# Experts: three sums in DRAM in turn, slot reads at the head of a step, rows asked for five tiles ahead, weights in sixteen slots

### What is the reference?

```python
x = hidden_states.reshape(-1, h)                      # T = 2048 tokens, h = 256
scores = softmax(x @ w_router.T)                      # E = 64 experts
topw, topi = top_k(scores, 6)
combine = zeros((T, E)).at[arange(T)[:, None], topi].add(topw)
routed = sum_e combine[:, e, None] * ((silu(x @ wg[e]) * (x @ wv[e])) @ wo[e])   # F_EXP = 176
out = routed + (silu(x @ swg) * (x @ swv)) @ swo      # shared expert
```

### Which lines change?

`NS = 3` sums in DRAM instead of two, taken in turn by the scatters; the GpSimd loop is unrolled by 24 tiles so that sum, semaphore and buffer are constants. The third sum is zeroed with the second, and the combine stage reads and adds it as well. The row buffers go from 4 to 8, with ScalarE's program asking for a tile's rows five tiles before it copies their transposes instead of two. The weights have 16 slots instead of 8, and the loops of SyncE and TensorE are unrolled by 16. TensorE reads both slot numbers from memory at the head of a step instead of just before the matmuls that use them.

```diff
--- before.py
+++ after.py
@@ -38,7 +38,8 @@
 KF = -(-FE // P)
 WX = KD * 2 * FE + KF * D
 XT = 160
-NW = 8
+NW = 16
+NS = 3
 ZW = 1076
 XW = D + 1 + 2 * TOPK
 FF = 1024
@@ -557,10 +558,11 @@
             for i in range(XT * XW // w):
                 sp.dma_start(slots[:, i * w:(i + 1) * w], zeros[:, :]).then_inc(zero_sem, 16)
 
-            flat_ = sum_dram[1].rearrange("(p r) d -> p (r d)", p=P)
-            for lo in range(0, flat_.shape[1], w):
-                hi = min(lo + w, flat_.shape[1])
-                sp.dma_start(flat_[:, lo:hi], zeros[:, 0:hi - lo]).then_inc(zero_sem, 16)
+            for more in sum_dram[1:]:
+                flat_ = more.rearrange("(p r) d -> p (r d)", p=P)
+                for lo in range(0, flat_.shape[1], w):
+                    hi = min(lo + w, flat_.shape[1])
+                    sp.dma_start(flat_[:, lo:hi], zeros[:, 0:hi - lo]).then_inc(zero_sem, 16)
             sp.dma_start(sum_dram[0][T:T + P, :], zeros[:, 0:D]).then_inc(zero_sem, 16)
 
         @block.tensor
@@ -1292,13 +1294,14 @@
 
 
 
-    NB = 4
+    NB = 8
     YB = 8
+    UP = YB * NS
     with ExitStack() as ctx:
         sb, ps, sem = opener(nc, ctx, "ex")
         ld_w = [sem(f"ld_w{i}") for i in range(NW)]
         ld_x = [sem(f"ld_x{i}") for i in range(NB)]
-        added = [sem(f"added{i}") for i in range(2)]
+        added = [sem(f"added{i}") for i in range(NS)]
         y_free, begun, mine_ok, part_ok, score_ok, none_ok, idx_ok = (
             sem(n) for n in ("y_free", "begun", "mine", "part", "score", "none", "idx"))
         xt_ps, xt_ok, gv_ps, sg_ok, h_ok, ht_ps, ht_ok, y_ps, y_ok, pad_ok = (
@@ -1326,19 +1329,26 @@
             pool.sem_inc(xt_ps, NB)
             pool.memset(h[:, :, FE:KF * P], 0.0).then_inc(pad_ok, 1)
 
-            def add(n, k):
-                if not (isinstance(n, int) and n < 2):
-                    pool.wait_ge(added[k % 2], 8 * (n - k % 2))
+            def add(n, k, turns):
+
+                if not (isinstance(n, int) and n < NS):
+                    pool.wait_ge(added[k % NS], 16 * turns)
                     pool.sem_inc(y_free, 1)
                 pool.wait_ge(y_ok, n + 3)
                 pool.sem_inc(begun, 1)
-                pool.indirect_dma_start(sum_dram[k % 2], bass.IndirectOffsetOnAxis(idx[k][:, 0:1], 0), y[k][:, :], None,
-                                        compute_op=ALU.add).then_inc(added[k % 2], 16)
+                pool.indirect_dma_start(sum_dram[k % NS], bass.IndirectOffsetOnAxis(idx[k % YB][:, 0:1], 0),
+                                        y[k % YB][:, :], None, compute_op=ALU.add).then_inc(added[k % NS], 16)
 
             pool.wait_ge(zero_sem, 16 * n_zero)
-            pipeline(pool, XT, YB, (1, add))
-            for done in added:
-                pool.wait_ge(done, 8 * XT)
+            for n in range(UP):
+                add(n, n, n // NS)
+            with pool.Fori(1, XT // UP) as c:
+                for k in range(UP):
+                    add(UP * c + k, k, YB * c + k // NS)
+            for n in range(XT // UP * UP, XT):
+                add(n, n, n // NS)
+            for i, done in enumerate(added):
+                pool.wait_ge(done, 16 * len(range(i, XT, NS)))
 
         @block.sync
         def _(sp):
@@ -1366,15 +1376,23 @@
                 last.then_inc(ht_ps, 1)
 
             def x_part(n, k):
-                pe.wait_ge(ld_x[k % NB], 4 * (n - k % NB) + 16)
+                pe.wait_ge(ld_x[k % NB], 16 // NB * (n - k % NB) + 16)
                 for c in range(KD):
                     last = pe.transpose(p_x[k % 2][:, c * P:(c + 1) * P], xs[:, k % NB, c * P:(c + 1) * P],
                                         st.c("ident"))
                 last.then_inc(xt_ps, 1)
 
+            at = {}
+
+            def gv_slot(n, k):
+                at["gv"] = slot(pe, n)
+
+            def y_slot(n, k):
+                at["y"] = slot(pe, n)
+
             def gv_part(n, k):
-                w = slot(pe, n)
-                pe.wait_ge(ld_w[k], 2 * (n - k) + 16)
+                w = at["gv"]
+                pe.wait_ge(ld_w[k], 16 // NW * (n - k) + 16)
                 pe.wait_ge(xt_ok, n + 1)
                 for c in range(KD):
                     last = pe.matmul(p_gv[k % 2][:, 0:2 * FE], xt[:, k % 2, c, :],
@@ -1383,7 +1401,7 @@
                 last.then_inc(gv_ps, 1)
 
             def y_part(n, k):
-                w = slot(pe, n)
+                w = at["y"]
                 pe.wait_ge(ht_ok, n + 1)
                 pe.wait_ge(y_ok, n + 1)
                 for c in range(KF):
@@ -1393,7 +1411,7 @@
                                      start=c == 0, stop=c == KF - 1)
                 last.then_inc(y_ps, 1)
 
-            pipeline(pe, XT, NW, (3, h_part), (0, x_part), (1, gv_part), (4, y_part))
+            pipeline(pe, XT, NW, (1, gv_slot), (4, y_slot), (3, h_part), (0, x_part), (1, gv_part), (4, y_part))
 
         @block.scalar
         def _(act):
@@ -1417,7 +1435,7 @@
                 act.activation(ht[:, k % 2], p_h[k % 2][:, 0:KF * P].rearrange("p (c t) -> p c t", c=KF),
                                ACT.Copy).then_inc(ht_ok, 1)
 
-            pipeline(act, XT, NB, (5, take_h), (2, take_x), (0, load), (3, gate))
+            pipeline(act, XT, NB, (8, take_h), (5, take_x), (0, load), (6, gate))
 
         @block.vector
         def _(dve):
@@ -1439,7 +1457,7 @@
 
 
             def match(n, k):
-                dve.wait_ge(ld_x[k % NB], 4 * (n - k % NB) + 16)
+                dve.wait_ge(ld_x[k % NB], 16 // NB * (n - k % NB) + 16)
                 dve.tensor_tensor(mine[:, k, :], xs[:, k % NB, D + 1:D + 1 + TOPK],
                                   st.c("slots")[:, ds(n, 1)].to_broadcast([P, TOPK]), ALU.is_equal).then_inc(mine_ok, 1)
 
@@ -1466,30 +1484,33 @@
     with ExitStack() as ctx:
         sb, ps, sem = opener(nc, ctx, "cb")
         y_ok, stat, agg = (sem(n) for n in ("y", "stat", "agg"))
-        ld = [[sem(f"ld{i}_{b}") for b in range(B)] for i in range(2)]
-        more = sb("more", [P, NT, D])
+        ld = [[sem(f"ld{i}_{b}") for b in range(B)] for i in range(NS)]
+        more = [sb(f"more{i}", [P, NT, D]) for i in range(1, NS)]
         stats = sb("stats", [P, NT, 6])
         block = ctx.enter_context(nc.Block())
 
         @block.sync
         def _(sp):
             for b in range(B):
-                for i, dst in enumerate((yout, more)):
+                for i, dst in enumerate((yout, *more)):
                     sp.dma_start(dst[:, b * TB:(b + 1) * TB, :],
                                  sum_dram[i][b * L:(b + 1) * L, :].rearrange("(t p) d -> p t d", p=P)
                                  ).then_inc(ld[i][b], 16)
-            for i in range(2):
+            for i in range(NS):
                 for b in range(B):
                     sp.wait_ge(ld[i][b], 16)
 
         @block.vector
         def _(dve):
             for b in range(B):
-                for i in range(2):
+                own = slice(b * TB, (b + 1) * TB)
+                dve.wait_ge(ld[0][b], 16)
+                for i in range(1, NS):
                     dve.wait_ge(ld[i][b], 16)
-                own = slice(b * TB, (b + 1) * TB)
-                dve.tensor_tensor(yout[:, own, :], yout[:, own, :], more[:, own, :], ALU.add).then_inc(y_ok, 1)
-                dve.wait_ge(y_ok, b + 1)
+                    if b + i > 1:
+                        dve.wait_ge(y_ok, (NS - 1) * b + i - 1)
+                    dve.tensor_tensor(yout[:, own, :], yout[:, own, :], more[i - 1][:, own, :], ALU.add).then_inc(y_ok, 1)
+                dve.wait_ge(y_ok, (NS - 1) * (b + 1))
                 for n in range(b * TB, (b + 1) * TB):
                     dve.bn_stats(stats[:, n, :], yout[:, n, :]).then_inc(stat, 1)
             dve.wait_ge(stat, NT)
@@ -2128,7 +2149,7 @@
 
     kvb_dram = nc.dram_tensor("kvb_dram", (T, H, KVW), F32, kind="Internal").ap()
     xs_dram = nc.dram_tensor("xs_dram", (XT * P, XW), F32, kind="Internal").ap()
-    sum_dram = [nc.dram_tensor(f"sum{i}_dram", (T + P, D), F32, kind="Internal").ap() for i in range(2)]
+    sum_dram = [nc.dram_tensor(f"sum{i}_dram", (T + P, D), F32, kind="Internal").ap() for i in range(NS)]
     with ExitStack() as ctx:
         def sb(c, name, shape, dt=F32):
             return c.enter_context(nc.sbuf_tensor(name, shape, dt))
@@ -2138,7 +2159,7 @@
         with ExitStack() as until_dispatch:
             zeros = sb(until_dispatch, "zeros", [P, ZW])
             zero_sem = until_dispatch.enter_context(nc.semaphore("slots_zeroed"))
-            n_zero = XT * XW // ZW + -(-(T // P + 1) * D // ZW) + 1
+            n_zero = XT * XW // ZW + (NS - 1) * -(-(T // P + 1) * D // ZW) + 1
             att = sb(until_dispatch, "att", [P, C, NC_ * G])
             with ExitStack() as delta:
                 mkv = sb(delta, "mkv", [P, NC_, G, C + KVW])
```

### Where does the old version spend its time?

The page is one execution under the profiler, slowest core; times in us unless marked ns, Lnnn a source line. Parts: engine busy times, 40 slices in busy tenths (PEclk is TensorE's granted clock), DMA queues, the critical chain, the costliest instruction groups (busy, mean ns, idle before and its releaser), DMA issues. The chain is left out here.

```text
span 1769.2 us, 51701 instructions
## 1 busy us (share of the span) xinstructions
PE 1281.2 (72%) x17016; PEld 889.7 (50%) x17018; DVE 899.9 (51%) x3047; ACT 574.9 (32%) x1508; POOL 613.3 (35%) x684
## 2 busy tenths in 40 slices
PE   4764115796455529999999999158799999389994
PEld 2454115784332216666666677136566666246663
DVE  3463794657782203444444455354455555446664
ACT  3421002433421103333333333034245445333333
POOL 0010002471217743555555566245011111234443
PEclk9855555998657759999999999669599999689997
DMA  2089870000003337888888866500000000100001
GB/s 78 11 117 66 256 304 3 1 0 6 2 24 121 133 106 180 202 204 209 205 197 197 209 116 106 122 19 1 7 2 2 2 2 2 61 12 0 0 0 48
DMA packets 114512, 147.42 MB, mean 83 GB/s; under 512 B 43008, under 2 KB 94464, under 8 KB 114176
## 3 DMA queue, kind: packets, MB, share of 16 engines
q1 hardware_dynamic: 63600, 89.60, 20.3%
q0 software_dynamic: 27648, 34.21, 11.4%
q10 hardware_dynamic: 23184, 22.57, 4.8%
HBM read 138.87 MB, written 67.24 MB: 116 GB/s over the span
## 5 line engine op out<-in xcount | busy, mean ns | idle before, releaser
L1335 POOL DMA_INDIRECT sum_dram<-ex_y,ex_idx x160 | 249.2, 1558 | 217.7 <-DMA sum_dram<-ex_y,ex_idx 147.9
L1380 PE MATMUL ex_p_gv<-ex_w,ex_xt 128*128 x640 | 224.6, 474 | 22.1 <-ACT ex_xt L1407 8.9
L1391 PE MATMUL ex_p_y<-ex_w,ex_ht 128*128 x640 | 165.8, 382 | 0.3 <-issue 0.3
L1380 PEld LDWEIGHTS ex_p_gv<-ex_w,ex_xt 128*128 128x128 f32 x640 | 110.3, 192 | 69.7 <-issue 36.3
L1391 PEld LDWEIGHTS ex_p_y<-ex_w,ex_ht 128*128 128x128 f32 x640 | 119.9, 190 | 46.0 <-issue 12.7
L1767 ACT ACTIVATE at_pt<-at_p_r 128x1024 f32<-128x1024 f32 (+3 forms) x128 | 90.0, 704 | 120.9 <-PE at_p_r L1843 115.5
L1720 POOL TENSOR_SCALAR_AFFINE_SELECT at_pt<-at_pt 128x512 f32<-128x512 f32 x64 | 40.8, 637 | 238.1 <-ACT at_pt L1767 238.1
L1843 PE MATMUL at_p_r<-at_q,ad_kt 32*128 32x128 f32 x1280 | 116.2, 313 | 3.3 <-DVE ad_qa L1739 3.0
L1732 DVE TENSOR_REDUCE at_off<-at_p_r 128x2 f32<-128x768 f32 (+2 forms) x96 | 66.2, 689 | 89.2 <-PE at_p_r L1812 88.8
L1281 POOL DMA_INDIRECT xs_dram<-dp_stg,dp_posu x96 | 92.6, 965 | 49.0 <-issue 24.7
L1843 PEld LDWEIGHTS at_p_r<-at_q,ad_kt 32*128 32x128 f32 x1280 | 91.1, 206 | 27.6 <-issue 16.6
(11 more groups left out here) (262 smaller groups left out, 2674.8 us busy)
## 6 DMA issues: line engine op xcount, KB each, us to landing
ex_w<-in_w_x SPq DMA_DIRECT2D x160, 608.0 KB
xs_dram<-zeros SPq DMA_DIRECT2D x40, 538.0 KB, 7.4
ex_xs<-xs_dram ACTq DMA_DIRECT2D x160, 134.5 KB
kvb_dram<-kvb SPq DMA_DIRECT2D x4, 1088.0 KB
mkv<-kvb_dram SPq DMA_DIRECT2D x64, 68.0 KB
sum_dram<-ex_y,ex_idx POOLq DMA_INDIRECT x160
sum_dram<-zeros SPq DMA_DIRECT2D x4, 538.0 KB, 9.0
x_res<-in_x SPq DMA_DIRECT2D x4, 512.0 KB, 7.1
```

The costliest lines, as they stand in the source:

```text
L1335: pool.indirect_dma_start(sum_dram[k % 2], bass.IndirectOffsetOnAxis(idx[k][:, 0:1], 0), y[k][:, :], None, compute_op=ALU.add).then_inc(ad ...
L1380: last = pe.matmul(p_gv[k % 2][:, 0:2 * FE], xt[:, k % 2, c, :], w_[:, ds(w, 1), c * 2 * FE:(c + 1) * 2 * FE].rearrange("p o f -> p (o f)" ...
L1391: last = pe.matmul(p_y[k % 2][:, 0:D], ht[:, k % 2, c, :], w_[:, ds(w, 1), own].rearrange("p o f -> p (o f)"), start=c == 0, stop=c == KF - 1)
```

### How long did it take before?

| | us |
|---|---|
| runs | 1752.85, 1760.35, 1804.7 (median 1760.35) |
| the profiled execution | 1770.97, span 1769.2 |
| TensorE (PE) busy | 1281.2 (72%) |
| VectorE (DVE) busy | 899.9 (51%) |
| ScalarE (ACT) busy | 574.9 (32%) |
| GpSimd (POOL) busy | 613.3 (35%) |
| DMA | 147.42 MB, mean 83 GB/s |

### What did the forecast say?

The prediction took GpSimd's scatter waits as pacing the expert stage, with TensorE or the DMA engines limiting afterwards. Its terms, -32 (stage) - 7 (lag) + 8 (third sum) = -31 us, gave about 1,729, stated as 1,728 us, range 1,704 to 1,750.

### What happened to the run time?

Slower: a run takes 2.9% more time than it did.

The changed kernel takes 1811.55 us (median of 4 runs, 1803.41 to 1814.27) against 1762.18 us before: ratio 1.0291, 95% interval 1.0233 to 1.0349. It is slower by 2.9%, where 1,728 us was forecast. The profiled execution took 1811.42 us, span 1809.5 us, 40.3 us longer than before. Executions of one kernel fall into a fast state and a slower one with a lower granted clock; the ratios here compare fast runs alone, while a time in us is the median of all runs.

What follows compares the result with a forecast made beforehand.

Steps and rivals of the forecast that it cites:

- GpSimd's wait for earlier scatters paces the stage: Expert stage: GpSimd waits 147.9 us in 78 waits for scatters; with three sums it could issue every 1.9 us.
- rows asked for five tiles ahead and slot numbers read earlier remove TensorE's short waits: Expert stage: earlier row fetches and slot reads remove 31.3 and 12.7 us of issue before TensorE's two weight loads.
- TensorE or the DMA engines remain as limits: Expert stage: once GpSimd stops pacing, what remains is TensorE, busy 45 to 47 of every 50 us, or the DMA engines.
- the stage would shrink by 32 us: Expert stage up to 1,020 us: TensorE's pace would save about 45 us, the DMA share allows about 30; 32 taken.
- The ceiling by DMA share: Expert stage: DMA share raised from a mean of 0.87 to 0.95 allows about 30 us of saving.
- TensorE's pace of 2.48 us a tile: Expert stage, 1,020 to 1,070 us without new weights: 2.48 us a tile, against 2.86 from 820 to 870 us.
- the last scatter's lag gives 7 us: End of expert stage: GpSimd's last scatter starts 10.6 us after VectorE's last result is begun; without the lag, 7 us off.
- the third sum's load and add cost 8 us: Combine: loading two sums takes 15.5 us; a third adds about half of the loading, 8 us.
- its zeroing costs nothing: Zeroing the third sum: four or five DMA issues of 1.25 us, behind VectorE work lasting to 260 us, add nothing.
- The strongest way to the other side: Expert stage: DMA engines already the limit, 2.86 us a tile stays, the third sum's 8 us is left; about 1,764 us.
- longer loop bodies stalling instruction delivery: Unrolled loops: given as an example of the still larger loss needed for slower by over 2%; no size of its own.
- slower by over 2%: Whole kernel: outcome given chance 0.06, against 0.43 for faster by over 2% and 0.51 for within 2%.

### Why was the prediction wrong?

The main cause of the measured 1811.55 us is SyncE's loop. With 16 weight slots it became 16 tiles long, 274 executed instructions in place of 138, and behind each taken branch SyncE stood still for 3.9 to 6.4 us: nine times, 51.1 us. SyncE had no lead to hide it, for its own instructions take 2.7 us a tile and TensorE needs 2.5; so each stall went through to TensorE, with the transfer of the next weights behind it. Shown by isolation: with 8 slots the kernel took 1754.98 us (0.9929 of the kernel before, timed beside it); with 8 slots and only SyncE's loop unrolled by 16 it took 1811.01 us (1.0249); with only TensorE's unrolled by 16 it took 1753.41 us (0.9952). The expert stage is 441.0 us long with 8 slots and 489.4 us in the whole change.

That the stall is a fetch of instructions rests on its coincidence with the instruction queue's packets: 51 of 8 KB in the stage against 2 before, two of them inside every stall, and none from 750 to 1,090 us with only TensorE's loop at 16 tiles. Why in eight stalls the first of the two starts only 2.9 to 3.9 us behind the branch is open.

By points:

- **That GpSimd's wait for earlier scatters paces the stage, and a third sum ends it**: right. The wait fell from 147.9 to 32.4 us, and with 8 slots the third sum was worth 1.5% (1754.98 against 1778.2 us with two sums). But another pace lay just beneath this one, as the next point but one says.
- **That rows asked for five tiles ahead and slot numbers read earlier remove TensorE's short waits, 31.3 and 12.7 us**: half right. With 8 slots and two sums they were 9.5 and 1.2 us. With the third sum added the first came to 27.9 us, up to 2.5 us at a time, and only when SyncE read one word a tile did it end (0.5 us): most of it was then TensorE waiting for SyncE.
- **That TensorE or the DMA engines remain as limits once GpSimd no longer is one**: this is the step that failed. SyncE was left out, and the doubling of its loop was put at nothing in the sum. It does no tensor work, so no busy time is given for it, but the queue's own waits in the kernel before name it: it waited 8.0 us in 8 times over 439 us of requests, so it was nearly always executing. Three reads of a word from memory (about 0.27 us each), their register work and range checks and the DMA issue make 17 instructions a tile. With GpSimd out of the way the stage falls on SyncE at 2.73 us a tile, just below the 2.76 us at which its requests went before, which is why even the kernel with 8 slots gained only 0.7%.
- **That the stage would shrink by 32 us, held by a DMA share of 0.95**: not reached, and for another reason than given (the forecast's own working allows about 30 us at that share, and 32 were taken). It grew by 36.9 us. When SyncE's instructions were cut to 9 a tile, with all else of the change in place, the gate matmuls' stretch fell by 48 us (444.3 to 396.2) to TensorE's 2.49 us a tile, at a DMA share of 0.97 to 0.99; and the kernel took 1732.0 us. The ceiling by DMA share was too low, at least for stretches of 50 us; TensorE's pace of 2.48 us a tile was read rightly.
- **That the last scatter's lag gives 7 us**: right, 10.6 to 3.8 us.
- **That the third sum's load and add cost 8 us**: about right, 6.1 us. **That its zeroing costs nothing**: right; the last zeroing is issued at 260.4 us and VectorE's work of that stage runs to 265.4 us.
- **The strongest way to the other side**, 1,764 us with the DMA engines as limit, was the wrong one. The one that came true, longer loop bodies stalling instruction delivery, was named in a half sentence without engine or price, and slower by over 2% was given 0.06. Its price could not be read from the kernel before, whose branches take 0.27 us; but that both loops double, and that one of them belongs to an engine without slack, could be.

The Trainium skill, "Runtime: NRT & Kernel Launch", section "Instruction fetch mechanics", says that an engine holds 32 KiB of instructions (512), TensorE 128 KiB (2048), refilled in blocks of 16 KiB (256 instructions), and that a taken branch whose target isn't in the current window of two blocks forces a fetch before it can go on. The runs agree in kind: SyncE's pass of 274 instructions stalls at the branch, its pass of 138 doesn't, nor does TensorE's of about 600. But 274 is less than 512, so by size alone the loop would fit; whether it lay across three blocks was not read, and the runs do not show it.

The price measured here is 5.7 us a branch on average. A pass of 146 instructions had none (with 16 slots and loops of 8 tiles, and with one word read a tile and a loop of 16 tiles). Where between 146 and 274 the stall begins was not tried.

### What carries over to other kernels?

List, for the stage to be changed, every engine that waits for nothing, those without tensor work included: the queue's own waits show it, and a queue that only issues DMAs can be the pacer by the reads and register work that each issue needs. Doubling the number of buffers often doubles an unrolled loop; ask of each engine whose loop grows how many instructions a pass has and whether it has lead enough to hide a fetch at the branch. Packing what an engine reads per step into one word is a cheap way to give it lead: here it turned a loss of 2.9% into a gain of 2.8%, by the ratios to the kernel before.

### What did the runs show of the hardware?

- A taken branch on SyncE cost 5.7 us on average with 274 executed instructions a pass (51.1 us in nine) and 0.27 us with 138 or 146; the instruction queue moved 51 packets of 8 KB in the stage with 274, and 2 with 138 in the kernel before. A pass of about 600 instructions on TensorE had 0.3 us at its branch, and with only that loop long the queue moved 5 packets in the stage, none of them from 750 to 1,090 us.
- One read of a 4-byte word with its register work and range check costs SyncE about 0.5 us from the start of the load to its check (665.2 to 665.7 us at the first tile): 0.27 us for the load, 0.15 us of register operations, and the rest between them. Going from three such reads to one took its own time a tile from 2.73 to 1.56 us.
- After an idle of 4 to 6 us TensorE's four gate matmuls took 2.71 in place of 1.35 us, at the lower of its two clock levels (1.2 instead of 2.4 GHz); the granted clock averaged 0.60 over the 4.3 us behind one such idle. That these slower matmuls lengthened the stage is not shown: averaged over seven passes, 16 tiles took SyncE 49.9 us in the whole change and 44.3 us with 8 slots, 5.6 us more, and the stall alone accounts for 5.4 (5.9 us in place of two branches of 0.27).
- The DMA share reached 0.99 at 233 GB/s over 50 us in which TensorE was busy for all 50.00 us, so the share of 0.91 in the kernel before was not yet a limit. The time from asking for a tile's rows to their landing was longer there, 5.5 us (median) against 3.1 us with 8 slots, and TensorE did not wait for them.
